# Probability-times-V products of a causal attention: two pieces per head group in place of four

**Trace summary.** One profiled execution on the slowest core, in us unless ns is written; L12 is line 12 of the kernel. 1 busy time (PEld: TensorE's weight loads), 2 busy tenths in 40 slices (PEclk: granted clock), 3 DMA queues, 4 the chain that ended last, 5 costly groups with the idle time before them and its releaser, 6 DMA issues.

```text
span 116.2 us, 2038 instructions; the slowest of 8 cores (113.7 to 116.2 us)
## 1 busy us (share of the span) xinstructions
PE 101.8 (88%) x724; PEld 55.3 (48%) x724; DVE 73.3 (63%) x241; ACT 58.0 (50%) x110; POOL 25.4 (22%) x68
## 2 busy tenths in 40 slices
PE   5989897979969898996999999989988999999900
PEld 2366544458952552442643453452525356546900
DVE  0623497697988269994896495741317960899180
ACT  3400542666882289200686385577750428245571
POOL 3095002700000710000063135045270025000000
PEclk9999999999999999999999999999999999589995
DMA  2799999997000029367207006100000000000003
GB/s 48 194 308 341 285 345 306 369 344 280 13 0 6 3 99 232 97 152 155 44 1 185 18 1 178 31 0 4 0 0 6 0 0 0 0 0 0 6 0 90
DMA packets 4801, 12.03 MB, mean 104 GB/s; under 512 B 781, under 2 KB 3190, under 8 KB 4535
## 3 DMA queue, kind: packets, MB, share of 16 engines
q1 hardware_dynamic: 4485, 11.76, 34.4%
q10 hardware_dynamic: 306, 0.14, 0.4%
HBM read 10.55 MB, written 1.31 MB: 102 GB/s over the span
## 4 chain that ended last, share of the span: by engine, by line
PE 60%; DVE 19%; ACT 10%; DMA 4%; issue 3%; POOL 1%; SPq 0%; ACTq 0%; DVEq 0%
PE banks L538 55%; DVE mx L1146 8%; DMA p<-in_p 4%; DVE st L916 2%; PE banks L640 2%; DVE prod L968 2%; ACT probs L485 2%; PE banks L804 1%; ACT hid L434 1%; DVE mv L922 1%; ACT wdnT L419 1%; ACT logs L381 1%; PE banks L560 1%; ACT rstd L382 1%; ACT x L532 1%
## 5 line engine op out<-in xcount | busy, mean ns | idle before, releaser
L1146 DVE TENSOR_REDUCE mx<-banks 128x1 f32<-128x512 f32 (+3 forms) x44 | 25.7, 633 | 7.5 <-PE banks L538 7.4
L485 ACT ACTIVATE probs<-banks 128x1024 f32<-128x1024 f32 x20 | 20.1, 1023 | 14.7 <-PE banks L538 14.6
L538 PE MATMUL banks<-idle 128*128 128x512 bf16 x88 | 25.2, 411 | 1.7 <-DVE idle L1036 1.2
L362 POOL TENSOR_SCALAR_AFFINE_SELECT probs<-probs 128x256 f32<-128x256 f32 (+1 forms) x28 | 11.7, 439 | 33.8 <-ACT probs L485 33.6
L538 PE MATMUL banks<-k_in_group,q_in_place 128*128 128x512 bf16 (+3 forms) x64 | 16.4, 302 | 1.0 <-DVE mx L1146 0.6
L538 PE MATMUL banks<-Q,K 73*128 73x384 bf16 (+2 forms) x64 | 14.2, 301 | 1.0 <-issue 1.0
L538 PEld LDWEIGHTS banks<-idle 128*128 128x128 bf16 x88 | 8.6, 104 | 12.1 <-issue 3.2
L538 PE MATMUL banks<-probs,V 128*32 128x512 f32 (+3 forms) x128 | 11.6, 444 | 0.6 <-POOL probs L362 0.6
L538 PE MATMUL banks<-causal,ident 128*128 128x128 bf16 (+1 forms) x52 | 11.6, 230 | 0.0
L538 PE MATMUL banks<-xT,p 128*128 128x256 f32 (+2 forms) x24 | 9.7, 518 | 0.9 <-ACT xT L445 0.8
L538 PEld LDWEIGHTS banks<-Q,K 73*128 73x128 bf16 x64 | 5.2, 97 | 9.7 <-issue 7.9
(11 more groups left out here) (140 smaller groups left out, 145.9 us busy)
## 6 DMA issues: line engine op xcount, KB each, us to landing
TW1T<-in_TW1T SPq DMA_DIRECT2D x1, 2048.0 KB, 18.4
TW2T<-in_TW2T SPq DMA_DIRECT2D x1, 2048.0 KB, 23.6
p<-in_p SPq DMA_DIRECT2D x2, 704.0 KB, 9.7
Q<-q_parts SPq DMA_DIRECT2D x12, 96.0 KB
K<-k_parts SPq DMA_DIRECT2D x12, 96.0 KB
p<-in_p SPq DMA_DIRECT2D x1, 828.0 KB, 12.9
k_parts<-qkp SPq DMA_DIRECT2D x2, 256.0 KB, 3.6
p<-in_p SPq DMA_DIRECT2D x1, 448.0 KB, 6.7
```

What stands on the lines that cost most here:

```text
L362: last = nc.gpsimd.affine_select(out=diagonals, in_=diagonals, pattern=[[0, diagonals.shape[1]], [1, P]], base=0, channel_multiplier=-1, c ...
L485: nc.scalar.activation(probs[:, g % 2, 2 * j:2 * j + 2, :], ps[:, bank:bank + 2, :], ACT.Exp, scale=SCALE)\
L538: return nc.tensor.matmul(o, lhsT, rhs, start=start, stop=stop, **kw)
L1146: nc.vector.tensor_reduce(out=mx[:, first:first + heads, t], in_=scores, op=ALU.max, axis=AX_X)\
```

**Starting point.**

- median of three runs: 117.72 us (116.95 to 117.83)
- profiled execution, time: 117.9 us
- profiled execution, span of its slowest core (core 7): 116.2 us
- spans of all cores: 113.7 to 116.2 us
- busy: TensorE, VectorE, ScalarE, GpSimd: 101.8, 73.3, 58.0, 25.4 us
- granted TensorE clock, 50 to 90 us: 1.00
- the attention's loop (first second-kind score to last product): 54.96 to 87.33 us

**Reference program.**

```python
q = jnp.einsum('bse,hde->bshd', x, Wq) + bq
k = jnp.einsum('bse,hde->bshd', x, Wk) + bk
v = jnp.einsum('bse,hde->bshd', x, Wv) + bv
mask = jnp.triu(jnp.full((s, s), -jnp.inf, dtype=x.dtype), k=1)
scores = (jnp.einsum('bqhd,bkhd->bhqk', q, k) + mask) * inv_scale
attn = jax.nn.softmax(scores, axis=-1)
out = jnp.einsum('bhqk,bkhd->bqhd', attn, v)
```

**Change tried.** The lags of the four pieces change; the pieces themselves do not. Key tile 0 moves from behind step 9 to behind step 11, directly ahead of key tile 1; key tile 3 moves from behind step 12 to behind step 13, directly ahead of key tile 2.

```diff
-WEIGH_AFTER = ((9, 0), (11, 1), (12, 3), (13, 2))
+WEIGH_AFTER = ((11, 0), (11, 1), (13, 3), (13, 2))
```

**After the run.** Run time went up by 1.2%.

The change made the kernel slower: 118.72 us (median of four runs, 118.68 to 121.32) against 117.44 us for the kernel before in the same comparison (four runs, 116.95 to 117.83). The ratio is 1.0122, with a 95% interval of 1.0066 to 1.0177; it leaves out a disturbed run. The measured time lies above the 117.4 us predicted and above the upper end of the range, 118.3 us.

What follows compares the result with a forecast made beforehand. TensorE was taken to bound the loop, at a granted clock of 1.00. Merges -0.8 us, third turn +0.3 and +0.2 us, sum -0.3 us: 117.4 us, range 116.6 to 118.3 us.

Steps and rivals of the forecast that it cites:

- The stand itself: Third turn, ahead of the last group's scores: TensorE arrives at 78.42 and stands about 0.9 us for the maxima.
- The net cost at the third turn: Third turn, last group: 0.3 us for the piece owed after the wait plus 0.2 us for scores held back.
- owing the moved piece of tile 0 behind the wait: Third turn: TensorE waits, then still owes the 512-column piece; the scores after the merged pieces come about 0.3 us later.
- merged tiles 3 and 2 would hold the pair of scores behind them back: Last group, after the third turn: merged tiles 3 and 2 delay the pair of scores behind them about 0.2 us more.
- The gain ahead of it: Groups 0 and 1, before the third turn: merges save 0.4 us in each group, in all about -0.8 us.
- The price of one border: Between second scores and products with V: a lone piece costs about 0.24 us beyond its stream; a merge saves about 0.2.
- the strongest way to the other side: First and second turns: same wait costs 0.5 us each beyond merge savings, VectorE's maxima stall bunched steps; about 118.3 us.

**Why the prediction was wrong.**

**The main cause, which the prediction lacked: the granted clock fell.** The change was forecast to gain 0.3 us and made the kernel about 1.2% slower (118.72 against 117.44 us). The loop, from the first scores of the second kind to the start of the last three pieces, took 30.8 us in the kernel before. Moving the piece of key tile 0 opened a stand (idle time) of 0.85 us on TensorE ahead of the last group's first scores. Behind it the granted clock was 0.54 for 3.7 us on the slowest core, and the merged products with V took 2.91 us instead of 1.71 us. Within one execution the loop took 32.4 us on the five cores whose clock fell and 30.8 us on the three whose clock did not: 1.6 us. With four useless products in the stand, and all else as in the changed kernel, the loop took 30.8 us on all eight cores, and the ratio to the kernel before was 1.0024 (0.9980 to 1.0069), in a later comparison than the 1.0122 of the changed kernel. The wait for the DMA was still there; what the filling took away was the idle time and with it the fall of the clock. In the profiles of the four kernels without the stand (the kernel before, the stand filled, the third group's piece put back, tiles 3 and 2 alone together) the clock fell in the loop on none of 32 cores; in the two with it, behind it on 8 of 16. The Trainium skill, "TensorE: Matmul & The Clock Gate", Part 1, says that the clock is at 1.2 or at 2.4 GHz according to how busy TensorE was lately. These runs agree that idle time decided here: a stand of 0.85 us cost a further 1.6 us on the cores whose clock fell, and none fell there with the stand filled.

**The stand itself was foreseen, and rightly.** The prediction said that TensorE would arrive at the last group's scores before the maxima's DMA, sent 1.7 us earlier, had landed, and stand for about 0.9 us. It stood 0.85 us. The step that failed came next: it priced this wait as engine time only, with every product behind it at full clock. In the kernel before the granted clock was 1.00 for the whole loop, and the prediction carried that over to an engine that was no longer kept busy.

**The net cost at the third turn, without the clock, was foreseen as +0.5 us and measured +0.51 to +0.55 us**, by luck: both of its parts were wrong and their errors cancelled. The forecast's sum was 0.3 us for owing the moved piece of tile 0 behind the wait, and 0.2 us because merged tiles 3 and 2 would hold the pair of scores behind them back. From the third turn of the maxima (the transposition of the last group's maxima on TensorE) to the last three pieces the kernel before took 8.93 us; with only the pieces of tiles 0 and 1 brought together, 9.71 us on a core that kept its clock (+0.78); with only those of tiles 3 and 2, 8.69 us (-0.24); with both, 9.44 to 9.48 us on the three cores of the changed kernel that kept their clock. Merging 3 and 2 gained there instead of costing. Nor did the 0.3 us come out of the rows of the kernel before: scores at 79.27 in place of 79.42, two of them holding the engine 0.53 us, then pieces of 1.00 and 0.79 us less about 0.2 us for the merge, put the next scores at about 81.4 in place of 80.74, some 0.65 us later.

**The gain ahead of it was foreseen as 0.8 us, four merges at 0.2 us, and was 0.55 to 0.60 us.** The price of one border was right, and the assumption that each saved border shortens the loop was wrong for half of them. With tiles 3 and 2 alone together, the stretch up to the third turn fell by 0.48 us (21.41 against 21.89 us), so 0.24 us per merge. With tiles 0 and 1 alone together it fell by 0.06 to 0.11 us in all (21.78 to 21.83 us). At the first turn the reason is in the trace of the changed kernel, core 3, timelines of TensorE and of the queue:

```profile
60.79 0.22 PE L538 MATMUL banks<-causal,ident 128*128 128x128 bf16 x1
61.10 0.38 PE L538 MATMUL banks<-Q,K 73*128 73x512 bf16 x1
...
59.30 0.53 SPq L294 DMA_DIRECT2D Q<-shp  x1
```

The last masking product starts at 60.79 and holds the engine about 0.06 us, and the next scores start only at 61.10, because their maxima's DMA was issued at 59.30 and lands some 1.7 us later, near 61.0. The prediction had named this wait as the strongest way to the other side, at 0.5 us for each of the first two turns beyond what the merges save; it opened at the first turn, but at about 0.25 us, which is what the merge saved. (Two such net costs and the 0.5 us of the third turn would add up to 119.2 us, and not to the 118.3 us named for that way.) In the second group the merge gained less than 0.1 us; the third of the bunched banks of maxima's scores starts 0.38 us behind the scores ahead of it, where elsewhere it is 0.22 us, which fits a wait for a bank of VectorE's maxima, but no run was made on that.

**Why the slowest core lost only 0.8 us of span.** In the profiled execution of the changed kernel its loop was 1.60 us longer, and it began within 0.01 us of the slowest core of before. It got 0.79 us back later: from the last three pieces to the end the kernel before took 30.42 us (116.2 less 85.78) and the changed one 29.63 us (117.0 less 87.37). The cause is a second fall of the clock, in the product of the expert weights with the gates, which the slowest core of before had and that of the changed kernel had not. In the kernel before, core 7, timeline of TensorE and then the stretch (granted clock third from the right):

```profile
98.93 3.37 PE L538 MATMUL banks<-TW1T,picked 128*32 128x256 f32 x32
...
106.87 3.73 PE L538 MATMUL banks<-p,probs 128*128 128x128 f32 x32
...
98.90:102.20 3.30, 3.30 (x33) 1.39 (x33) 2.91 (x9) 0.46 (x2) 0.00 (x0) 0.56 0.00 0
```

In the changed kernel, core 3, the same two views:

```profile
100.52 1.93 PE L538 MATMUL banks<-TW1T,picked 128*32 128x256 f32 x32
...
106.82 1.95 PE L538 MATMUL banks<-p,probs 128*128 128x128 f32 x16
109.39 2.05 PE L538 MATMUL banks<-p,probs 128*128 128x128 f32 x16 [0.62 <-DVE p L1180]
...
100.50:102.40 1.90, 1.90 (x34) 0.96 (x34) 1.63 (x6) 0.45 (x2) 0.00 (x0) 1.00 0.00 0
```

From that product to the last group of products (`banks<-p,probs`) the kernel before took 7.94 us and the changed one 6.30 us: the fall cost 1.64 us. But from there to the end it took 9.33 us against 10.18 us, as TensorE ran through where that of the changed kernel waits 0.62 us for VectorE; so 0.85 us came back and 0.79 us were left.

The kernel before thus had a fall of the clock of its own, at 99 to 102 us on four of its eight cores, the slowest among them; the three pieces to the end took 30.4 to 30.5 us on those and 29.6 us on the other four. The slowest core of the changed kernel had a costlier one in the loop in its place: 1.6 us, of which nothing came back.

**What stays open.** The medians of the two kernels differ by 1.3 us and their profiled executions by 0.8 us; the profiled execution of the kernel before, at 117.9 us, was slower than all four of its timed runs, and only profiled executions can be taken apart. Why a stand of 0.85 us brought the clock down on some cores and not on others was not tried, nor why the core that falls in the loop does not fall later. Nor is it settled whether two kernels that leave tile 0 of the third group where it was are faster as a whole. With tiles 3 and 2 alone together the loop was 0.7 us shorter than before, and with the third group's piece put back into the changed kernel 0.8 us: their ratios of 0.9974 and 0.9955 have intervals of half a per cent to each side, and 0.7 us is 0.6% of the time.

**What to carry to other kernels.**

A piece of work that looks freely movable may be what fills a wait. Before moving it, look at what the next instruction waits for and when that lands; here TensorE, without the piece, had to stand 0.85 us for the maxima's DMA. If a stand on TensorE can't be avoided, price what follows it at the lower clock as well as at the full one, and try filler products: with four of them the loop took 30.8 us on all eight cores, where it had taken 32.4 us on five of eight. Where several borders between kinds of products are to be merged, merge them one at a time: tiles 3 and 2 gave 0.24 us per group; tiles 0 and 1 gave about 0.1 us in all in the first two groups, cost 0.8 us at the third turn, and brought the fall of the clock.

**What the runs showed of the hardware.**

- A stand of 0.85 us on TensorE was followed by a granted clock near 0.5 on five of eight cores in the changed kernel and on three of eight with only tiles 0 and 1 together, and by an undiminished clock on the others. A stand of 1.16 us, at the loop's start on core 3 of the changed kernel, was followed by no fall: its first scores at 54.95 us ran at the spacing of full clock. With tiles 3 and 2 alone together, one of 2.10 us in the same place (core 4) was not either: clock 1.00 from 55.90 to 60.00. So the length of one stand does not decide it by itself.
- None of the eight cores whose clock fell behind the third turn, in the changed kernel and with tiles 0 and 1 alone together, fell again in the product with the expert weights. Of the 39 cores of the profiles of all six kernels without a fall in the loop, 14 had one there (1.93 us became 2.84 to 3.62 us). This was seen and not explained.
- One change from full-width products to these 32-column products and back costs about 0.24 us of TensorE: this is what merging tiles 3 and 2 gave per group. In the trace a piece of tile 3 and one of tile 2 hold the engine 0.35 and 0.57 us apart, and 0.78 us together, and one gap of about 0.09 us ahead of a piece goes as well. The Trainium skill, "TensorEngine Tiling (Array Packing)", Key Properties, says that a change of the tiling mode drains TensorE; the trace agrees with a price of that kind, without showing the drain.
